# Last attention of a four-layer network: the joining of expert outputs regrouped and moved by two to three tiles

### What does this kernel compute?

```python
# per row: x is the residual, e1 and e2 the outputs of its two experts, w1 and w2 their weights
x = x + w1 * e1 + w2 * e2                        # "join", by gathers from YB
mean, var = x.mean(-1), x.var(-1)
xn = (x - mean) / sqrt(var + 1e-5)               # input of the last attention
q, k, v = xn @ wq, ctx @ wk, ctx @ wv            # 16 heads of 8, blocks of 64 rows
probs = softmax(q @ k.T / sqrt(8))
x = x + tanh(g) * ((probs @ v) @ wo + bo)
```

### What does the change do?

The groups of joined tiles become one or two tiles. Each group's mean and variance come from one `bn_aggr` per tile instead of six small operations on the whole group. In steady steps tile t + 7 is joined instead of t + 9, and in the opening steps fewer tiles are joined per step; a list of its own says which tiles are gathered in which step, t + 9 in steady steps instead of t + 11. Two tiles are gathered before the first step instead of three.

```diff
-JOINED_GROUPS = ((0, 1), (1, 2), (2, 3), (3, 4), (4, 6), (6, 8), (8, 12), (12, 16))
+JOINED_GROUPS = ((0, 1), (1, 2), (2, 3), (3, 4), (4, 5), (5, 7), (7, 9), (9, 11), (11, 13), (13, 15), (15, 16))
...
 def joined_in(t):
-    return [u for u in {-5: (1,), -4: (2, 3), -3: (4, 5), -2: (6, 7)}.get(t, (t + 9,)) if u < T]
+    return [u for u in {-5: (1,), -4: (2,), -3: (3,), -2: (4,), -1: (5, 6)}.get(t, (t + 7,)) if u < T]
+
+def fetched_in(t):
+    return [u for u in {-5: (2,), -4: (3,), -3: (4,), -2: (5, 6), -1: (7,), 0: (8, 9)}.get(t, (t + 9,)) if u < T]
+
+def moments_of_group(nc, dve, m, s, lo, hi, g):
+    dve.wait_ge(s.in_bn_done, g + 1)
+    for t in range(lo, hi):
+        out = nc.vector.bn_aggr(m.moments[:, t, :], m.bn6[:, t, :])
+    out.then_inc(s.in_stats, 1)
+    upto(dve, s.in_stats, g)
+    nc.vector.tensor_scalar(m.mean[:, lo:hi], m.moments[:, lo:hi, 0], -1.0, None, ALU.mult).then_inc(s.mean_ready, 1)
+    nc.vector.tensor_scalar(m.work.base[:, lo:hi], m.moments[:, lo:hi, 1], 1.0, LN_EPS, ALU.mult, ALU.add)\
+        .then_inc(s.in_var_ready, 1)
...
                     if u == hi - 1:
                         last.then_inc(s.in_bn_done, 1)
-                        stats_of_group(nc, dve, m, s, slice(lo, hi), g)
+                        moments_of_group(nc, dve, m, s, lo, hi, g)
...
-            for u in range(3):
+            for u in range(2):
                 pairs_of(u)
             scales_of([0])
             for t in steps:
                 spread_keys(t + 2)
                 normal_output(t - 1)
-                for u in joined_in(t):
-                    pairs_of(u + 2)
+                for u in fetched_in(t):
+                    pairs_of(u)
                 scales_of(joined_in(t))
```

More of the change, by code:

```diff
@@ L1791, in program @@
         m.kraw, m.kq, m.bias0 = sb("kraw", [P, D], BF16), sb("kq", [P, D], BF16), sb("bias0", [P, D], BF16)
+        m.moments = sb("moments", [P, T, 2])
         m.scales, m.rks = sb("scales", [P, 4]), sb("rks", [P, 1])
```

### What does the profiler show before the change?

How to read it: one execution, slowest core, us unless ns; L and a number is a source line. 1 busy time by engine, 2 the same in 40 slices (tenths; PEclk the granted TensorE clock), 3 DMA queues, 4 the chain that set the end, 5 groups by cost and what they waited for, 6 DMA issues and landing times. The chain is left out here.

```text
span 785.0 us, 17107 instructions
## 1 busy us (share of the span) xinstructions
PE 535.7 (68%) x5762; PEld 443.5 (56%) x5762; DVE 518.2 (66%) x1618; ACT 363.4 (46%) x964; POOL 354.1 (45%) x473
## 2 busy tenths in 40 slices
PE   0789971139998649998577359993478896862740
PEld 0377750116787439998445359992266673552640
DVE  4299985974878645554587656664569784676464
ACT  0478842715665313443236127763267683630540
POOL 2267753124453165554683265545875331005350
PEclk9799995557999759999778569997589997985795
DMA  7000000965000002224420012222110001000116
GB/s 242 0 3 2 3 2 0 340 204 212 6 19 9 28 18 65 73 69 141 160 58 28 27 28 74 70 66 47 40 29 19 2 3 28 27 1 9 29 31 161
DMA packets 41109, 46.55 MB, mean 59 GB/s; under 512 B 6144, under 2 KB 33408, under 8 KB 40256
## 3 DMA queue, kind: packets, MB, share of 16 engines
q1 hardware_dynamic: 34912, 33.74, 13.3%
q0 software_dynamic: 5248, 10.76, 5.9%
q10 hardware_dynamic: 864, 0.97, 0.4%
HBM read 32.87 MB, written 12.32 MB: 58 GB/s over the span
## 5 line engine op out<-in xcount | busy, mean ns | idle before, releaser
L1532 POOL DMA_INDIRECT xg<-XN,tok x80 | 83.7, 1046 | 68.1 <-PE bankA L1646 51.4
L1640 PE MATMUL S<-xgT,w 128*128 128x128 f32 x688 | 98.1, 289 | 2.1 <-ACT xgT L1600 2.1
L1632 PE MATMUL PT<-w,probs 128*128 128x128 f32 x640 | 87.1, 280 | 8.9 <-DVE w L1565 4.6
L1640 PEld LDWEIGHTS S<-xgT,w 128*128 128x128 f32 x688 | 89.8, 204 | 4.2 <-ACT xgT L1600 4.2
L371 POOL TENSOR_TENSOR kexp<-kT,consts 128x512 f32<-128x512 f32 x48 | 50.0, 1041 | 83.8 <-ACT qT L507 83.8
L1632 PEld LDWEIGHTS PT<-w,probs 128*128 128x128 f32 x640 | 80.0, 196 | 10.1 <-issue 10.1
L251 DVE TENSOR_REDUCE rowmax<-S 128x16 f32<-128x1024 f32 x48 | 58.5, 1218 | 32.6 <-PE S L583 32.5
L152 POOL DMA_INDIRECT ctx<-YB,desti x64 | 61.7, 964 | 31.1 <-issue 14.1
L1600 ACT COPY xgT<-bankA 128x128 f32<-128x128 f32 x89 | 23.7, 266 | 98.7 <-PE bankA L1646 98.7
L498 ACT ACTIVATE probs<-probs 128x1024 f32<-128x1024 f32 x48 | 50.8, 1059 | 37.9 <-DVE probs L266 32.5
L598 PE MATMUL PT<-consts,probs 128*128 128x128 f32 x384 | 54.5, 287 | 8.2 <-ACT probs L498 7.8
(11 more groups left out here) (324 smaller groups left out, 1320.3 us busy)
## 6 DMA issues: line engine op xcount, KB each, us to landing
YB<-ys SPq DMA_DIRECT2D x72, 64.0 KB
WA<-in_moe SPq DMA_DIRECT2D x1, 4096.0 KB, 16.7
WB<-in_moe SPq DMA_DIRECT2D x16, 256.0 KB, 5.6
WA<-in_moe SPq DMA_DIRECT2D x4, 1024.0 KB
YS<-xg SPq DMA_DIRECT2D x1, 2048.0 KB, 23.3
XN<-probs SPq DMA_DIRECT2D x6, 256.0 KB, 2.5
xg<-XN,tok POOLq DMA_INDIRECT x80, 3.5
ctxT<-in_ctxT SPq DMA_DIRECT2D x1, 1024.0 KB, 14.0
```

Of the source, the lines that this page charges most:

```text
L1532: nc.gpsimd.indirect_dma_start(m.xg[u % R][:], None, m.XN, bass.IndirectOffsetOnAxis(ap=m.tok[:, u:u + 1], axis=0))\
L1632: out = nc.tensor.matmul(Y[p][:, 0:D], hT[p][:, k * P:(k + 1) * P], m.w2[p][:, k * D:(k + 1) * D], start=(k == 0), stop=(k == FC - 1))
L1640: out = nc.tensor.matmul(H_[q][:, k * P:(k + 1) * P], m.w1[q][:, k * P:(k + 1) * P], m.xgT[q][:], start=True, stop=True)
```

### How fast was the old version?

| | |
|---|---|
| time, median of 3 runs | 789.4 us (786.29 to 792.22) |
| the profiled execution, its own time | 786.98 us |
| its span | 785.0 us |
| busy over the span | PE 535.7, DVE 518.2, ACT 363.4, POOL 354.1 us |
| gathers of the joins, all layers with them (L152) | 64, 61.7 us of POOL, mean 964 ns |
| mean granted TensorE clock | 0.821 |

### Faster or slower?

Faster: a run takes 1.2% less time than it did.

| | before | after |
|---|---|---|
| time, median of 7 runs | 789.4 us (785.52 to 792.77) | 780.43 us (777.89 to 780.95) |
| span of the profiled execution | 785.0 us | 778.9 us |

The kernel is faster: the ratio is 0.988, with a 95% interval of 0.9855 to 0.9905. That is about 9.5 us, between 7.5 and 11.4 us. The forecast was 785.5 us, with a range of 781 to 790 us.

A forecast was written before the change was run, and what follows sets the result against it. GpSimd was taken to bound the last attention's opening, VectorE the steps between scores, where joins moved. Six gathers fewer (-7.5 us) and three joins more (+3.7 us) gave -3.8 us, so 785.5 us, between 781 and 790 us.

The forecast's parts named there:

- its first step: Opening of the last attention: GpSimd is the bound, and fewer gathers ahead of the first spread keys save 7.5 us.
- 6 x 1.25 = 7.5 us: Opening: six gathers fewer on GpSimd, each 0.95 us plus a gap of 0.30 us, about 1.25 us.
- it would cost little: Opening: less gathered in hand costs little; join and statistics proceed while GpSimd issues the next two gathers, about 2.5 us.
- idle through the whole opening: Opening of the last attention: TensorE is idle until it scores the first tile at 564.56 us.
- three joins, 3.7 us given back: Steps between scores: eleven tiles joined instead of eight, VectorE fullest; three more joins cost 3.7 us.
- The step that was left out: Aggregation replaces three dependent small operations per group, without a size; one scaling group of two tiles less, also without one.
- The way to a slower kernel: Scaling every second step delays keys and VectorE's additions, about 1 us in each of eleven steps: 793 us; over 1% slower 0.05.

### Why was the prediction wrong, though its first step held?

The main cause of the gain is that GpSimd issues ten gathers instead of sixteen ahead of the first spread keys of the last attention, the keys times the head mask for which TensorE's first scores wait. Counted from the first gather of this stage, they came at 17.06 us instead of 24.89 us. With everything else of the change in place and only the old schedule of joins and gathers put back, with its pairing of tiles, the stage ended 6.96 us later (110.61 against 103.65 us, two kernels on one chip; their whole-kernel medians are 788.01 and 783.07 us). The other part of the change, the aggregation and the smaller groups, ended the stage 3.90 us sooner when it was put alone into the kernel before (110.61 against 114.51 us). Both together are 10.9 us of stage, and the kernel's measured gain is 9.5 us, 7.5 to 11.4. These stage times are of one trace each; the kernel after, traced twice, ended the stage at 103.58 and 103.65 us.

**What held.** The prediction said that GpSimd bounds the opening and that six gathers fewer are worth 6 x 1.25 = 7.5 us; the first spread keys came 7.83 us sooner. That this is so close is partly luck, as two things without a term nearly cancel: the scaling of one group of two tiles, 0.97 us on GpSimd, no longer stands ahead of the keys, and GpSimd waits 0.73 us for the first statistics. That wait is what gathering only one tile ahead brought, and the prediction had said that it would cost little. Putting one tile's two gathers back in front delayed the first spread keys by 1.8 us and the end by 1.6 us, so the start of this stage is passed on to its end. TensorE, however, was not idle through the whole opening, as the prediction has it: it waited 5.72 us for the first spread keys and had done projections ahead of that.

**The step that failed first: three joins, 3.7 us given back.** The prediction took VectorE, the fullest engine at 12.85 of 15 us, as the limit of the steps between scores, so that each join moved there would cost its full 1.2 us. The new schedule of joins gave back 7.76 - 6.96 = 0.8 us. A step is here the time from one residual addition, which ends VectorE's work on a tile, to the next, and the steps of the kernel after are of two kinds:

```profile
598.16 0.26 DVE L300 RECIPROCAL rden<-PT 128x16 f32<-128x16 f32 x1 [0.78 <-PE PT L668]
...
603.15 0.25 DVE L300 RECIPROCAL rden<-PT 128x16 f32<-128x16 f32 x1
...
614.61 0.17 DVE L112 TENSOR_TENSOR x_sum<-bn 128x8 f32<-128x8 f32 x1
...
615.47 0.35 DVE L160 SCALAR_TENSOR_TENSOR x<-ctx,wt,x 128x128 f32<-128x128 f32 x1
...
619.30 0.24 DVE L300 RECIPROCAL rden<-PT 128x16 f32<-128x16 f32 x1
```

In the step that ends at 598.66 us, of 5.3 us, a tile is joined but no pair completed, and VectorE stands idle for 0.78 us (first line) until TensorE has weighted the values. In the next, of 5.0 us, a pair is completed, and VectorE comes to the same operation without a wait (second line). With the old schedule and the new statistics the last steps have no join. One of these also took 5.3 us, and VectorE stood idle in it for 1.70 us. So in a step of the first kind a join fills time in which VectorE would wait. Of the three moved joins one stands ahead of the first residual addition; from the first spread keys up to there it is 19.0 and 19.2 us in the two traces of the kernel after and 19.1 us with the old schedule. So that one cost nothing to be seen. The other two stand in two steps that take 4.98 + 5.88 = 10.86 us instead of 5.29 + 4.84 = 10.13 us without them. The loss comes with the second, from 613.91 to 619.79 us: VectorE also forms the statistics of eight finished tiles there (third line), joins a tile (fourth line) and has no wait at all (last line). Nearly all of the 0.8 us is lost there, where a join meets other work of VectorE.

When every one of the eleven joins was made 0.77 us dearer by four unused operations, 8.5 us in all, the stage became 3.7 us longer, 43% of it. The steps agree: those that complete a pair went from 4.98 to 5.62 us, and those in between, with 0.78 us to spare, stayed at 5.3 us. A busy share of 86% hid that VectorE sets the length of only every second step.

**The step that was left out: the statistics and the groups, 3.9 us.** The prediction named the aggregation and gave it no term, and it gave none to the smaller groups. With groups of two and the old schedule, the aggregation alone ended the stage 1.8 us sooner (110.61 against 112.44 us). It took 0.45 us from each of three steps that complete a pair, 4.98 us instead of 5.43, and 0.5 us from the time up to the first residual addition.

Splitting the groups of four into pairs alone, with the old statistics, ended the stage 2.1 us sooner (112.44 against 114.51 us), and the whole kernel took 0.9965 of before, with an interval of 0.9928 to 1.0001. The obvious reason is not the one: in the kernel before, GpSimd once stood 6.66 us for the last tile of a group of four, the next spread keys stood behind it, and scores waited 1.46 us for them, but the two steps around this wait became shorter by only 0.02 and 0.04 us when it went. Most of the 2.1 us lies where the trace of before has two long additions (1.86 and 1.57 us instead of 0.35 us) and a fall of the granted clock, which are not in the other trace. Whether the groups of four brought these about, or chance did, stays open.

**The sum.** -7.5 + 3.7 = -3.8 us was forecast; the stage shows -7.8 + 0.8 - 3.9 = -10.9 us, the 3.9 being 1.8 for the aggregation and 2.1 that are not assigned. The way to a slower kernel, that small groups scaled in every second step would hold up the next spread keys and cost each of eleven steps 1 us, did not come: scores did wait about 0.5 us for spread keys behind such a scaling, at 603.48 and 613.74 us, but the joined steps, 5.3 to 6.3 us apart before, are 5.0 to 5.9 us apart after.

**What stays open.** In the kernel after, with only the six old operations put back for the aggregation, the stage ended 5.3 us later, not 1.8 us. Of this 2.6 us lie in two steps, one with a stretch at the lower clock and one with an addition of 1.59 us beside GpSimd's work. Whether these two follow from the slower statistics or were chance of one execution, one trace can't say; the ratio to the kernel before, 0.988 with an interval of 0.9817 to 0.9943, does not tell it apart from the kernel after. It is open too why the program took longer behind the stage in the traces with the new schedule, 132.0 to 134.5 us against 131.4 to 131.9.

### What carries over to other kernels?

When an in-order queue does both the filling of a pipeline and its first real work, count what stands ahead of the first item that another engine waits for: a prefetch depth that is good in the steady state is paid in the opening, here 1.25 us for each gather, and arrives at the end nearly whole. Before charging moved work at full price to the fullest engine, look at each kind of step for itself: where that engine waits in the step, work up to the length of the wait is free, and where it does not wait, the price is full. A long wait in a queue, even one that another engine then waits for, is worth only what the step around it loses: compare that step with one without the wait before giving it a price.

### What did the runs show of the hardware?

VectorE's addition of a join, normally 0.35 us, took 1.86 us at 578.04 us and 1.57 us at 600.51 us in the kernel before, and 1.59 us at 583.84 us in the kernel after with the six old operations put back for the aggregation. Each time GpSimd worked on SBUF tensors meanwhile, and the addition ended just behind its spread keys: at 579.90 us against 579.74, at 602.08 against 601.93, and at 585.43 against 585.26. The Trainium skill, "SBUF — State Buffer", section "SBUF: two separate sides", says that GpSimd and a VectorE operation with two SBUF inputs take a shared pair of ports exclusively, for a whole instruction, and that the other one blocks. Both inputs of this addition lie in SBUF, and the ends agree with that; the addition at 578.04 us is recorded as beginning 0.25 us before GpSimd's first operation, the other two as beginning 0.03 to 0.04 us behind it, so the records don't show who took the ports first. No experiment here took GpSimd's operation away.

TensorE's granted clock is 0.50, the lower of its two levels (1.2 of 2.4 GHz), through the opening, up to 574 us before and 572 us after. In the kernel before it fell again inside the stage, to 0.60 and 0.54 in the slices from 606 to 610 us, after 4 us in which TensorE was busy for 2.50 us. The residual additions around it stand 6.3 us apart, against 5.3 us at the same place when only the groups were split; there the clock did not fall. The kernel after shows no such fall within the stage.
